# Causal maximum of the diagonal score blocks: one VectorE instruction adds the mask and takes the maximum, in place of mask matmuls and a plain maximum

## What was changed

The quad of mask matmuls of the diagonal units is gone, with its bf16 mask tile. GpSimd instead makes a float32 tile `causal` of 128 x 512, zero but for the masked triangle of its last 128 columns. For a diagonal unit VectorE runs `tensor_tensor_reduce`: it adds the last `w` columns of `causal` to the bank, writes the sums to one of two SBUF tiles that nobody reads (`masked_out`), and puts the maximum into `max_part`. A wait guards the reuse of those two tiles. Units off the diagonal keep `reduce_max`. Some SBUF tiles change their place, and the wait for the masks moves from TensorE to VectorE.

```diff
--- before.py
+++ after.py
@@ -157,8 +157,10 @@
         w_gu_all = sb("w_gu", 24576, [P, KT * GU], F16)
         w_dn_all = sb("w_dn", 47104, [P, IT * D], F32R)
         prob = sb("prob", 110592, [P, PR, HG, C])
-        y = sb("y", 159744, [P, 2, C])
-        sums_sb = sb("sums_sb", 163840, [P, C])
+        y = sb("y", 155648, [P, 2, C])
+        masked_out = [sb("masked_out0", 159744, [P, C]), sb("masked_out1", 163840, [P, C])]
+        causal = sb("causal", 161792, [P, C])
+        sums_sb = sb("sums_sb", 153600, [P, C])
         packed = sb("packed", 165888, [P, 2, PW], I32)
         code = sb("code", 171520, [P, 2, PW], I32)
         down_val = sb("down_val", 177152, [P, PW])
@@ -662,20 +664,20 @@
 
             def masks():
                 ident, ident16, identb = keep["ident"], keep["ident16"], keep["identb"]
-                mask_qk, mask_kq = keep["mask_qk"], keep["mask_kq"]
+                mask_kq = keep["mask_kq"]
                 nc.gpsimd.memset(qkv_eps[:, :], EPS).then_inc(const_done, 1)
                 nc.gpsimd.memset(ident[:, :], 0.0).then_inc(masks_set, 1)
                 pool.wait_ge(masks_set, 1)
                 nc.gpsimd.affine_select(out=ident[:, :], in_=ident[:, :], compare_op=ALU.not_equal, fill=1.0, base=0,
                                         pattern=[[-1, P]], channel_multiplier=1).then_inc(masks_cut, 1)
-                for t in (ident16, identb, mask_qk, mask_kq):
+                for t in (ident16, identb, causal, mask_kq):
                     nc.gpsimd.memset(t[:, :], 0.0).then_inc(masks_set, 1)
                 pool.wait_ge(masks_set, 5)
                 for t in (ident16, identb):
                     nc.gpsimd.affine_select(out=t[:, :], in_=t[:, :], compare_op=ALU.not_equal, fill=1.0, base=0,
                                             pattern=[[-1, P]], channel_multiplier=1).then_inc(masks_cut, 1)
 
-                nc.gpsimd.affine_select(out=mask_qk[:, :], in_=mask_qk[:, :], compare_op=ALU.is_ge, fill=MASKED, base=0,
+                nc.gpsimd.affine_select(out=causal[:, C - P:C], in_=causal[:, C - P:C], compare_op=ALU.is_ge, fill=MASKED, base=0,
                                         pattern=[[-1, P]], channel_multiplier=1).then_inc(masks_cut, 1)
                 nc.gpsimd.affine_select(out=mask_kq[:, :], in_=mask_kq[:, :], compare_op=ALU.is_ge, fill=MASKED, base=0,
                                         pattern=[[1, P]], channel_multiplier=-1).then_inc(masks_cut, 1)
@@ -992,9 +994,19 @@
 
                 for g, c, t, j, b in todo:
                     n = unit[0]
+                    if n == 0:
+                        dve.wait_ge(masks_cut, 5)
                     dve.wait_ge(mx_ready, n + 1)
-                    nc.vector.reduce_max(max_part[:, t * HG + j, b:b + 1], mx_ps[n % XR][:, 0:bank_width(c, t, b)], X)\
-                      .then_inc(mx_free, 1)
+                    w = bank_width(c, t, b)
+                    if b == c:
+                        if n >= 2:
+                            dve.wait_ge(mx_free, n - 1 + MX0 + XR)
+                        nc.vector.tensor_tensor_reduce(masked_out[n % 2][:, 0:w], mx_ps[n % XR][:, 0:w], causal[:, C - w:C],
+                                                       1.0, MASKED, ALU.add, ALU.max,
+                                                       max_part[:, t * HG + j, b:b + 1]).then_inc(mx_free, 1)
+                    else:
+                        nc.vector.reduce_max(max_part[:, t * HG + j, b:b + 1], mx_ps[n % XR][:, 0:w], X)\
+                          .then_inc(mx_free, 1)
                     unit[0] += 1
                     if (t, j, b) == (TC - 1, HG - 1, c):
 
@@ -1339,12 +1351,8 @@
                 pe.wait_ge(mx_free, MX0 + n + 1)
                 for m, strip in enumerate(STRIPS):
                     last = nc.tensor.matmul(mx_ps[bank][strip, 0:w], q_st[s][0:ROWM, j, q0 + m * HD:q0 + (m + 1) * HD],
-                                            k_st[s][0:ROWM, j, b * C:b * C + w], start=True, stop=(b < c),
+                                            k_st[s][0:ROWM, j, b * C:b * C + w], start=True, stop=True,
                                             tile_position=(0, m * HD))
-                if b == c:
-                    for m, strip in enumerate(STRIPS):
-                        last = nc.tensor.matmul(mx_ps[bank][strip, w - P:w], keep["identb"][:, strip],
-                                                keep["mask_qk"][:, :], start=False, stop=True, tile_position=(0, m * HD))
                 last.then_inc(mx_ready, 1)
                 unit[0] += 1
 
@@ -1572,8 +1580,6 @@
                             if i:
                                 pe.wait_ge(mx_free, MX0 + XR + unit[0])
                             transposes(i + 1)
-                        if (i, u) == (1, 0):
-                            pe.wait_ge(masks_cut, 5)
                         for x in FIRST_AT.get((i, u), []):
                             if x[2:] == (0, 0, 0):
                                 pe.wait_ge(first_loaded[x[1]], 96)
@@ -1625,7 +1631,7 @@
 
         keep = {
             "ident": sb("ident", [P, P]), "ident16": sb("ident16", [P, P], F16), "identb": sb("identb", [P, P], BF16),
-            "mask_qk": sb("mask_qk", [P, P], BF16), "mask_kq": sb("mask_kq", [P, P], BF16),
+            "mask_kq": sb("mask_kq", [P, P], BF16),
             "gates": sb("gates", [P, 2, KT]), "ffn_mod": sb("ffn_mod", [P, 2, KT]),
         }
         io["w_dn_lo"] = nc.dram_tensor("w_dn_lo", [P, IT * D], F32R, kind="Internal").ap()
```

## The program it belongs to

```python
mod = (_silu(L0_c) @ L0_wmod).reshape(1, 6, 1, -1)          # sa, ca, ga, sb, cb, gb
h = _layernorm(x, axis=-1) * (1 + ca) + sa
q, k, v = heads(h @ w_qkv + b_qkv)                           # 16 heads of 32, 2048 tokens
attn = jnp.einsum('bhqd,bhkd->bhqk', q, k) * scale
attn = jnp.where(causal, attn, -jnp.inf)
attn = jax.nn.softmax(attn, axis=-1)                         # needs the maximum of each row
y = jnp.einsum('bhqk,bhkd->bhqd', attn, v) @ w_out + b_out
x = x + ga * y
x = x + gb * ffn(_layernorm(x, axis=-1) * (1 + cb) + sb)     # silu gate, up, down, rms norm
```

## Baseline

| what | value |
|---|---|
| time, median of 3 runs | 1124.6 us (1120.5 to 1127.83) |
| the profiled execution: its own time, its span | 1129.74 us, 1127.6 us |
| PE busy | 1022.7 us (91%) |
| DVE (VectorE) busy | 808.2 us (72%) |
| ACT (ScalarE) busy | 556.4 us (49%) |
| mask matmuls of the units, L1346 | x1024, 63.6 us busy |
| maxima, L996 | x640, 369.4 us busy, 607 ns mean, first at 73.1 us, last at 693.6 us |
| VectorE, PSUM and SBUF in, SBUF out, 128x512, L1083 | 748 ns mean |

### Profiler output for the unedited kernel

The page is one execution under the profiler, slowest core; times in us unless marked ns, Lnnn a source line. Parts: engine busy times, 40 slices in busy tenths (PEclk is TensorE's granted clock), DMA queues, the critical chain, the costliest instruction groups (busy, mean ns, idle before and its releaser), DMA issues.

```text
span 1127.6 us, 28787 instructions
## 1 busy us (share of the span) xinstructions
PE 1022.7 (91%) x12112; PEld 582.1 (52%) x12112; DVE 808.2 (72%) x1415; ACT 556.4 (49%) x1052; POOL 254.8 (23%) x246
## 2 busy tenths in 40 slices
PE   2989899899999999999999999989998898899896
PEld 2857566455545444454444554444653554455354
DVE  6776566688678887797778775227678778777765
ACT  4311112465765657665576666564255244424533
POOL 0000000000242111144111330003432623533443
PEclk8999899999999999999999999999999999999998
DMA  8443433543121541136410311022010201200000
GB/s 319 148 143 101 141 103 119 94 94 99 44 76 52 124 122 38 37 83 157 122 48 28 99 45 34 20 104 77 10 48 0 76 1 38 74 0 0 19 19 37
DMA packets 54173, 84.40 MB, mean 75 GB/s; under 512 B 9442, under 2 KB 29922, under 8 KB 53922
## 3 DMA queue, kind: packets, MB, share of 16 engines
q1 hardware_dynamic: 36370, 43.18, 11.9%
q10 hardware_dynamic: 12386, 19.42, 6.8%
q0 software_dynamic: 5296, 20.06, 6.2%
HBM read 58.52 MB, written 24.12 MB: 73 GB/s over the span
## 4 chain that ended last, share of the span: by engine, by line
PE 68%; DVE 12%; ACT 8%; DMA 6%; issue 5%; POOL 2%; SPq 0%; DVEq 0%; ACTq 0%; POOLq 0%
PE y_ps L1421 9%; PE mx_ps L1341 9%; PE sc_ps L1395 8%; PE sum_ps L1433 8%; PE qk_ps L1564 7%; PE d_ps L1482 4%; PE d_ps L1483 4%; PE f_ps L1451 4%; ACT q_st L730 3%; PE v_ps L1564 3%; ACT prob L741 2%; PE acc_ps L1500 2%; PE acc_ps L1502 2%; DMA recip<-recip_row 2%; PE acc_ps L1501 2%
## 5 line engine op out<-in xcount | busy, mean ns | idle before, releaser
L996 DVE TENSOR_REDUCE max_part<-mx_ps 128x1 f32<-128x512 f32 (+3 forms) x640 | 369.4, 607 | 97.3 <-PE mx_ps L1341 47.6
L741 ACT ACTIVATE prob<-sc_ps 128x512 f32<-128x512 f32 (+3 forms) x640 | 306.4, 534 | 205.8 <-PE sc_ps L1395 102.9
L1341 PE MATMUL mx_ps<-k_st,q_st 96*32 96x512 f16 (+3 forms) x2560 | 237.5, 352 | 19.8 <-DVE max_part L996 19.8
L1083 DVE SCALAR_TENSOR_TENSOR gu<-d_ps,sc,gu 128x512 f32<-128x512 f32 x264 | 191.4, 748 | 68.9 <-PE d_ps L1483 65.4
L1395 PE MATMUL sc_ps<-q_st,k_st 97*32 97x512 f16 (+3 forms) x2560 | 191.2, 349 | 9.0 <-ACT q_st L730 6.7
L1433 PE MATMUL sum_ps<-prob,ones 128*32 128x512 f32 (+3 forms) x1280 | 149.4, 529 | 3.3 <-issue 3.3
L1421 PE MATMUL y_ps<-prob,v_g 128*32 128x512 f32 (+3 forms) x1280 | 150.1, 535 | 2.5 <-ACT y L752 2.0
L1341 PEld LDWEIGHTS mx_ps<-k_st,q_st 96*32 96x32 f16 x2560 | 78.7, 96 | 123.2 <-DVE max_part L996 65.3
L772 ACT ACTIVATE gu<-a_ps,sc 128x512 f32<-128x512 f32 x88 | 60.6, 689 | 157.4 <-PE a_ps L1483 131.3
L1482 PE MATMUL d_ps<-h_hi_c,w_gu 128*128 128x512 f16 x264 | 102.7, 389 | 22.1 <-DVE gu L1083 21.3
L1395 PEld LDWEIGHTS sc_ps<-q_st,k_st 97*32 97x32 f16 x2560 | 73.5, 97 | 72.1 <-ACT prob L741 24.9
(11 more groups left out here) (150 smaller groups left out, 1459.7 us busy)
## 6 DMA issues: line engine op xcount, KB each, us to landing
packed<-in_packed POOLq DMA_DIRECT2D x24, 352.0 KB, 3.7
qk_parts<-qs SPq DMA_DIRECT2D x32, 256.0 KB, 2.3
mod_w<-in_wmod ACTq DMA_DIRECT2D x6, 1024.0 KB, 7.2
k_st<-qk_parts ACTq DMA_DIRECT2D x9, 512.0 KB, 5.5
q_st<-qk_parts ACTq DMA_DIRECT2D x9, 512.0 KB, 5.4
v_rows<-vf SPq DMA_DIRECT2D x16, 256.0 KB, 2.0
recip<-recip_row SPq DMA_DIRECT2D x16, 256.0 KB
y_cols<-y POOLq DMA_DIRECT2D x16, 256.0 KB, 3.1
```

Of the source, the lines that this page charges most:

```text
L741: nc.scalar.activation(prob[:, at % PR, j, lo(c, k):C], sc_ps[entry[0] % BR][:, lo(c, k):C], ACT.Exp).then_inc(prob_ready, 1)
L996: nc.vector.reduce_max(max_part[:, t * HG + j, b:b + 1], mx_ps[n % XR][:, 0:bank_width(c, t, b)], X)\
L1083: nc.vector.scalar_tensor_tensor(out=gu[:, o % 2, s, :], in0=d_ps[n % DB][:, :], scalar=sc_gu[:, s * IT + o, k:k + 1], in1=gu[:, o % 2, s, :],
L1341: last = nc.tensor.matmul(mx_ps[bank][strip, 0:w], q_st[s][0:ROWM, j, q0 + m * HD:q0 + (m + 1) * HD], k_st[s][0:ROWM, j, b * C:b * C + w], ...
```

## Expected

The prediction took TensorE's stream to set the time in the attention rounds. From 1124.6 us it took 13.8 us for removed mask quads and added 2 us for longer waits on VectorE: 1112.8 us, range 1103 to 1125 us.

## On the chip

New time over old: 0.9896, so faster.

| | before | changed | ratio, 95% interval |
|---|---|---|---|
| first comparison (4 runs, 4 runs), median | 1123.73 us | 1111.63 us | 0.9896 [0.9855, 0.9937] |
| second comparison (17 runs, 6 runs), median | 1124.48 us | 1115.58 us | 0.9928 [0.9908, 0.9949] |
| the profiled executions' spans | 1127.6 us | 1110.1 us, 1111.4 us | |

The changed kernel is 0.7 to 1.0% faster, 8 to 12 us. The ratio of a comparison is an estimate of its own and not the quotient of the two medians, so the two can differ by some tenths of a per cent.

What follows compares the result with a forecast made beforehand.

Steps and rivals of the forecast that it cites:

- The size of a mask quad: TensorE's stream, diagonal units: each removed mask quad moves the chain on by 0.06 us, 15.4 us for all 256.
- Nine tenths of them on the path: Attention rounds: ScalarE leads around row-maxima copies and in short diagonal rounds, so 13.8 us of 15.4 us are gained.
- The cost on VectorE: Diagonal units: 0.09 to 0.15 us more each, 23 to 38 us of VectorE time, 2 us on the path.
- VectorE stays off the path: Attention rounds: VectorE stays below 90% busy, most added work off the path; TensorE's 9.1 us of bank waits grow.
- an instruction of half the rate: VectorE, diagonal units: 1.4 us per 512 columns, some 120 us more, about 1150 us total; slower by over 1%: 0.11.

## Review

### Why the prediction was right, and which of its terms was not

**The main cause.** The change is faster because TensorE's in-order stream sets the time of the attention, and 256 quads of mask matmuls left it. In every run the clock granted to TensorE falls for some microseconds from 2.4 to 1.2 GHz; with half of that time taken off its busy time, TensorE was busy for 472.2 us of the attention before and for 460.0 us after; over all traces of kernels with the masks and without them that is 12.1 us less for 224 quads. A kernel that issues the mask quads twice was busy 10.8 us longer there and took 8.8 us more in all. The other 32 quads stood between the projections, which ended 2.1 us earlier; issued twice there, they moved that end by 0.1 us only, so their share is less sure. The feed-forward part, untouched, took 423.5 and 422.9 us.

**The size of a mask quad: right, a little high.** The profile counted 63.6 us of busy time for the mask matmuls, 0.25 us for each quad. The prediction took 0.06 us instead, the step by which the chain of waits moved on. Measured: 0.054 us (12.1 / 224), by which the 256 x 0.06 = 15.4 us become 13.8 us. It is the time of 128 columns at one column for each period of 2.4 GHz (0.053 us), and a quad 512 columns wide moves the chain on by 0.22 us, four times as much; the four matmuls of a quad run side by side and the rest of each record is latency under the next ones. The Trainium skill, page "TensorE: Matmul & The Clock Gate", section "Wait — 56ns, not 53.3ns?", has 55.6 ns from start to start for matmuls 128 columns wide at the full clock; the 54 ns found here for a quad of four agree within 2 ns.

**Nine tenths of them on the path: right in kind, the gain somewhat too large.** The prediction expected 13.8 us of the 15.4, and gave the missing tenth to places where ScalarE leads. TensorE's stream gave 12.1 + 2.1 = 14.2 us. Some of that comes back as waits for ScalarE, which became no faster: TensorE's waits for the row maxima's copies and for the copy of y in the attention were 6.7 + 2.0 = 8.7 us with the masks and 7.9 + 2.7 = 10.6 us in each of the three traces without (6.3 us with masks twice). So 14.2 - 1.9 = 12.3 us remain, eight tenths of the 15.4. Between the medians are 12.1 us in the first comparison and 8.9 us in the second.

**The cost on VectorE: the term that was mis-sized.** The prediction put 0.09 to 0.15 us more on each diagonal unit, 23 to 38 us of VectorE time, and from that 2 us on the path. Measured: VectorE's busy time rose by 1.4 us in all, and the path by nothing that can be seen: with the mask quads put back beside the fused instruction, the kernel took 0.9985 [0.9968, 1.0002] of the time before. The fused instruction takes 688 ns at 512 columns, the plain maximum 687. The accumulator's read shows 83 ns, but the next maximum starts at the same time as the read or 0.04 us after it, while the fused instruction still runs, so adding the two durations was the mistake. That an fp32 operand in PSUM leaves `tensor_tensor` and `tensor_reduce` at the same rate is what the Trainium skill says, page "VectorE: DVE Perf Modes", section on the perf-mode tier table; 688 and 687 ns agree for this fused form.

**How near the number came, and why.** 1112.8 us were predicted, 1111.63 and 1115.58 us measured. Part of that is luck: the gain on TensorE was put 1.5 us too high (13.8 against 12.3), the loss on VectorE 2 us too high, and the two errors cancel.

**VectorE stays off the path: right, with a limit that can be named.** TensorE waited 9.4 us for maxima in the attention before, 9.0 and 7.8 us in the two traces of the changed kernel. It could not well be otherwise, as VectorE was given 1.4 us more to do; its idle time was not put to the test. With the fused instruction issued twice on every diagonal unit it was: VectorE had 92 us more to do in the attention, these waits were 30.5 us, and the kernel took 1160.03 us (one run). The prediction had named an instruction of half the rate as the strongest way to the other side, and about 1150 us for it.

**How sure the split is.** Taking only the masks away, with the plain maximum kept, gave a ratio of 0.9944 [0.9922, 0.9965], the fused instruction with the masks kept 0.9985, and both together 0.9928: 0.9944 x 0.9985 = 0.9929, so the parts add up. By these ratios alone one would give 6 us to the masks and 2 us to the fused instruction. TensorE's busy time says otherwise: at equal clock it is 472.2 and 472.4 us with the masks and 460.0 to 460.3 us without, whichever maximum VectorE runs. In the times of the runs the clock explains a part only: the runs with the masks alone taken away had a mean granted clock of 0.979 against 0.983 before, and moved to the same clock (at 0.56 us for 0.001 of clock, as the runs of one kernel differ among themselves) they are 8.5 us shorter than before, the changed kernel's 10 and 12 us. So 1 to 2 us for the fused instruction can't be told from nothing by the times. The 1% of this change is as large as what one kernel varies by from run to run (17 runs of the kernel before: 1123.45 to 1130.93 us), and the gain of a single comparison, 12 or 9 us, is known no better than by some 4 us.

### What to carry to other kernels

When a small matmul leaves a TensorE stream that sets the time, count the step by which the chain moves on (0.054 us for a quad 128 columns wide here), not the busy time of its line (0.25 us). The mask moved to VectorE for nothing because the fused instruction takes the time of the plain maximum that it replaces (688 and 687 ns): VectorE stayed at 389 us busy of 487. Work that really comes on top is another matter: 92 us of it, to 481 us busy of 530, made the attention 42 to 43 us longer. For an instruction with an accumulator, look at start-to-start times in the timeline; the durations of the two records overlap and don't add.

### What the runs showed of the hardware that was not expected

The accumulator's read costs next to nothing: its record of 83 ns starts at 507.36 us with the following maximum, before the fused instruction's record ends at 507.43. At 512 columns it added about 0.05 us in one place: 0.66 us from the fused instruction's start to the next one's, against 0.61 us for a plain maximum in the kernel before.

Time at the lower clock is part of the spread from run to run of one kernel, but not all of it. Ten runs of the changed kernel lay between 1110.29 us (clock 0.989) and 1121.25 us (clock 0.978); multiplied by the clock, the standard deviation of their spans falls from 2.2 to 1.9 us in the first comparison and from 2.7 to 1.6 us in the second. In the 17 runs of the kernel before it rises, from 1.9 to 2.7 us. So a product of span and clock is no safe measure by itself; a few hundredths of a microsecond per quad were read from TensorE's busy time in the traces.

One stretch at the lower clock came right behind 2.96 us in which TensorE stood still and waited for nothing that the profile shows. Stalls of this kind, 0.6 to 5.7 us in all in the attention, came in all six traces of the kernels with and without masks, most of them near its start, so a part of a difference of 1% between two single runs can be theirs. What causes them no run here shows.
